# Joining the two halves of an attention output on GpSimd instead of by an accumulating DMA

## Chip, cores, metric

The kernel runs on one core of a Trainium2 chip. The metric is the device time of one execution in microseconds. Engines: TensorE (PE in the profile), VectorE (DVE), ScalarE (ACT), GpSimd (POOL), SyncE (SP, which here only issues DMAs).

## What is computed

One block of a vision model on 48 x 48 = 2304 tokens of 384 channels, all in float32: layer norm, attention with 12 heads of width 32 and a decomposed relative position bias, a projection, then a mixture of 8 experts with two chosen per token. The change touches attention alone:

```python
attn = einsum('bqd,bkd->bqk', q * scale, k)
attn = softmax(attn + bias, axis=-1)      # bias = rel_h + rel_w, from q and two tables
out = einsum('bqk,bkd->bqd', attn, v)     # 12 heads, 2304 queries, 2304 keys
x = x + out @ proj_w + proj_b
```

## The kernel before

The program runs phases one after the other: qkv, tables of the relative bias, attention, projection, gates, experts. TensorE's operands are a rounded float32 format, so each operand is carried as a rounded part ("hi") and the rest ("lo").

**Attention** is built in units. A unit is one tile of 128 keys against a block of 768 queries: 18 tiles x 3 query blocks = 54 units per head, 12 heads, 648 units. Scores lie as keys x queries. For a unit n:
- `scores` (lines 749, 752): four matmuls of 384 columns into one of two bank pairs of `ps_s`; waits for `f_ok`, the second exponential of unit n - 2.
- ScalarE `exps`: the exponential rounded into `p_hi` (line 836, ring of 4) and again in full into `p_f` (line 842, 2 buffers). The second waits until the `low` of unit n - 2 has read its buffer.
- `low` (line 595): `p_lo = p_f - p_hi`. Units with idx % 3 = 2 do it on GpSimd, the others on VectorE.
- `pv` (line 762): four matmuls of 384 columns, `val` against `p_hi` and `p_lo`. `val` has 65 columns: v rounded (32), the rest of v (32) and ones. So the accumulator `ps_o` has 65 rows: 0 to 31 the product with the rounded v, 32 to 63 that with its rest, row 64 the sums of the softmax.
- two matmuls for the row maxima of the next head (line 738, `ps_m`), each reduced by VectorE (line 883) before its bank is used again.

TensorE runs three units ahead with the scores: in its loop over k it issues the scores of unit k + 3, a maximum matmul, `pv` of k, the other maximum matmul. The maxima run 12 units behind a head's start (SHIFT), so the last head has none from k = 12 on. Maxima of a block are negated, transposed on TensorE at k = 32, 50 and 14 (of the next head), copied by ScalarE and go through DRAM (`m_d`) into `query_rest` by `load_max` on SP's queue.

**Leaving a block.** After 18 units ScalarE and VectorE copy half of `ps_o` each into `o_t[g]`, 65 x 768, two buffers (lines 853 and 900). Both wait before that for the buffer's stores of two blocks ago. Then `store` on SP writes rows 0 to 31 to `o_d` in DRAM (line 648) and row 64 to `sums_d`. When the first has landed (`high_out`), GpSimd's `joined` issues a DMA that adds rows 32 to 63 onto it in DRAM (line 708). `joined` stands in GpSimd's order behind the `low` of idx % 18 = 8 of the following block, so the wait for the landing holds up the next `low`. SP's order per head (`rest`): load keys and values of the next head; for each block its `load_rest` (2.2 MB, spread to six variants), `store`, and for blocks 0 and 1 `load_max`; then `load_hi` of the head after next and `load_max` of block 2. One engine's instructions run in their order; the queues of different engines are independent.

Of the kernel before, what the change touches and what calls it, by code (L numbers as in the profile page):

```python
# [21 lines left out]
HEADS = 12  # L22
HD = C // HEADS
TILES = S // P
TB = 384
# [485 lines left out]
def phase_attention(nc, qk_hi_d, qk_lo_d, rel_hi_d, rel_lo_d, v_d, m_d, o_d, sums_d, key_hi0, key_rest0, room):  # L511
# [11 lines left out]
    with ExitStack() as ctx:  # L523
# [19 lines left out]
        neg_m = [sb(f"neg_m{i}", [P, 6]) for i in range(QBLOCKS)]  # L543
        neg_mt = [sb(f"neg_mt{i}", [6, P], F32R) for i in range(QBLOCKS)]
        o_t = [sb(f"o_t{i}", [VW, 2, TB]) for i in range(2)]
        ps_s = ctx.enter_context(nc.psum_tensor("ps_s", [P, 4, 512], F32))
        ps_m = ctx.enter_context(nc.psum_tensor("ps_m", [P, 2, 512], F32))
        ps_o = ctx.enter_context(nc.psum_tensor("ps_o", [P, 2, 512], F32))
# [17 lines left out]
        negt_ok = sem("negt_ok")  # L566
        acc_a = sem("acc_a")
        acc_d = sem("acc_d")
        high_out = [sem(f"high_out{i}") for i in range(2)]
        ot_out = [sem(f"ot_out{i}") for i in range(2)]  # L570
        low_out = [sem(f"low_out{i}") for i in range(2)]
        all_in = sem("all_in")
        block = ctx.enter_context(nc.Block())

# [31 lines left out]
        def _(sp):  # L606
# [36 lines left out]

            def store(h, par, b):
                g = (QBLOCKS * par + b) % 2
                sp.wait_ge(acc_a, QBLOCKS * h + b + 2)
                sp.wait_ge(acc_d, QBLOCKS * h + b + 2)
                sp.dma_start(o_d[bass.ds(h * HD, HD), b * QB:(b + 1) * QB], o_t[g][0:HD, :, :].rearrange("r c n -> r (c n)")).then_inc(high_out[g], 16)
                sp.dma_start(sums_d[bass.ds(h, 1), b * QB:(b + 1) * QB],
                             o_t[g][VW - 1:VW, :, :].rearrange("r c n -> r (c n)")).then_inc(ot_out[g], 16)  # L650

            def rest(h, par):
                sp.wait_ge(pv_ok, UNITS * h + RING)
                load_kv(h + 1, 1 - par)
                for b in range(QBLOCKS):

                    sp.wait_ge(s_ok, UNITS * h + TILES * (b + 1))
                    load_rest(h + 1, b)
                    store(h, par, b)
                    if b < 2:  # L660
                        load_max(h + 1, b)
                if h < HEADS - 2:
                    sp.wait_ge(s_ok, UNITS * (h + 1) + LEAD)
                    load_hi(h + 2, par)
                load_max(h + 1, 2)

            load_hi(0, 0)
            load_kv(0, 0)
# [3 lines left out]
                load_max(0, b)  # L672

            sp.wait_ge(hot_ok, HOT_STEPS)
            sp.wait_ge(s_ok, LEAD)
            load_hi(1, 1)
            load_max(0, 2)
            for h in range(loop_heads):
                rest(h, h % 2)
            rest(HEADS - 2, 0)  # L680

            for g in range(2):
                sp.wait_ge(ot_out[g], 16 * QBLOCKS * OALL_HEADS // 2)
                sp.wait_ge(low_out[g], 16 * QBLOCKS * OALL_HEADS // 2)
            for c in range(KC):
                rows = min(P, OALL_HEADS * HD - c * P)
                sp.dma_start(o_all[0:rows, c, :], o_d[c * P:c * P + rows, :]).then_inc(all_in, 16)
            for b in range(QBLOCKS):
                store(HEADS - 1, 1, b)
            for g in range(2):  # L690
                sp.wait_ge(ot_out[g], 16 * QBLOCKS * HEADS // 2)
                sp.wait_ge(low_out[g], 16 * QBLOCKS * HEADS // 2)
            sp.wait_ge(all_in, 16 * KC)

        @block.gpsimd
        def _(pool):
            pool.memset(ident[:], 0.0).then_inc(ident_ok, 1)
            pool.wait_ge(ident_ok, 1)
            pool.affine_select(out=ident[:], in_=ident[:], compare_op=ALU.not_equal, fill=1.0, base=0,
                               pattern=[[-1, P]], channel_multiplier=1).then_inc(ident_ok, 1)  # L700
            one_hots(pool, key_hi[1], key_rest[1], hot, hot_ok)

            def joined(n):

                h, b = n // QBLOCKS, n % QBLOCKS
                g = n % 2
                pool.wait_ge(high_out[g], 16 * (n // 2) + 16)
                pool.dma_start(o_d[h * HD:(h + 1) * HD, b * QB:(b + 1) * QB], o_t[g][HD:2 * HD, :, :].rearrange("r c n -> r (c n)"),
                               accum_op=ALU.add).then_inc(low_out[g], 16)

            FIRST = 3 * POOL_EVERY
            JOIN = 8

            def head(h, par, last=False):
                for idx in range(FIRST - 1, UNITS + FIRST - 1, POOL_EVERY):
                    if idx < UNITS:
                        low(pool, UNITS * h + idx, par, idx)
                    elif not last:
                        low(pool, UNITS * h + idx, 1 - par, idx - UNITS)
                    n = QBLOCKS * h + idx // TILES - 1  # L720
                    if idx % TILES == JOIN and idx < UNITS and n >= 0:
                        joined(n)

            for idx in range(POOL_EVERY - 1, FIRST - 1, POOL_EVERY):
                low(pool, idx, 0, idx)
            for h in range(loop_heads):
                head(h, h % 2)
            head(HEADS - 2, 0)
            head(HEADS - 1, 1, last=True)
            joined(QBLOCKS * HEADS - 1)  # L730

        @block.tensor
        def _(pe):
# [94 lines left out]
        @block.scalar  # L828
        def _(act):
            def exps(h, par, idx, turn=None):  # L830
                n = UNITS * h + idx
                bank, r = 2 * (idx % 2), (2 * par + idx) % RING
                act.wait_ge(s_ok, n + 1)

                act.wait_ge(pv_ok, n + 1)
                act.activation(p_hi[r][:], ps_s[:, bank:bank + 2, 0:TB], ACT.Exp).then_inc(hi_ok, 1)  # L836
                if turn is not None:
                    act.copy(neg_mt[turn][:], ps_s[0:6, bank, TB:TB + P]).then_inc(negt_ok, 1)

                if UNITS * h + idx >= 2:  # L840
                    act.wait_ge(*(lo_done(h, idx - 2) if idx >= 2 else lo_done(h - 1, idx - 2 + UNITS)))
                act.activation(p_f[idx % 2], ps_s[:, bank:bank + 2, 0:TB], ACT.Exp).then_inc(f_ok, 1)  # L842

            def head(h, par, last=False):
                for k in range(UNITS):
                    if k % TILES == TILES - 1:
                        b = k // TILES
                        g = (QBLOCKS * par + b) % 2
                        act.wait_ge(pv_ok, UNITS * h + k + 1 + RING)
                        if QBLOCKS * h + b >= 2:  # L850
                            act.wait_ge(ot_out[g], 16 * ((QBLOCKS * h + b) // 2))
                            act.wait_ge(low_out[g], 16 * ((QBLOCKS * h + b) // 2))
                        act.copy(o_t[g][:, 0, :], ps_o[0:VW, 0, 0:TB]).then_inc(acc_a, 1)
                    up, idx = unit_at(par, k)
                    if not (last and up != par):
                        exps(h + (up != par), up, idx, turned_at(k, last))

            act.sem_inc(acc_a, 1)
            act.sem_inc(f_ok, 2)
            for b in range(2):  # L860
                act.wait_ge(turned, b + 1)
                act.copy(neg_mt[b][:], ps_o[0:6, b, 0:P]).then_inc(negt_ok, 1)

            act.wait_ge(hot_ok, HOT_STEPS)
            for idx in range(LEAD):
                exps(0, 0, idx)
            for h in range(loop_heads):
                head(h, h % 2)
            head(HEADS - 2, 0)
            head(HEADS - 1, 1, last=True)  # L870

        @block.vector
        def _(dve):
# [17 lines left out]
            def head(h, par, last=False):  # L891
                for k in range(UNITS):
                    if k % TILES == TILES - 1:
                        b = k // TILES
                        g = (QBLOCKS * par + b) % 2
                        dve.wait_ge(pv_ok, UNITS * h + k + 1 + RING)
                        if QBLOCKS * h + b >= 2:
                            dve.wait_ge(ot_out[g], 16 * ((QBLOCKS * h + b) // 2))
                            dve.wait_ge(low_out[g], 16 * ((QBLOCKS * h + b) // 2))
                        dve.tensor_copy(o_t[g][:, 1, :], ps_o[0:VW, 1, 0:TB]).then_inc(acc_d, 1)  # L900
                    tp, s = chunk_at(h, par, k)
                    maxima = not (last and tp != par)
                    number = UNITS * (h + 1) + k - SHIFT
                    if maxima:
                        reduce_half(number, s, 0)
                    up, idx = unit_at(par, k, LOW_LEAD)
                    if not (last and up != par) and idx % POOL_EVERY < POOL_EVERY - 1:
                        low(dve, UNITS * h + k + LOW_LEAD, up, idx)
                    if maxima:
                        reduce_half(number, s, 1)  # L910
                        negated(number, s)

            dve.sem_inc(acc_d, 1)
            dve.sem_inc(pv_ok, RING)
# [962 lines left out]
```

## Time and profile before

| | |
|---|---|
| time, median of 3 runs | 2349.04 us (2347.47 to 2351.94) |
| profiled execution: its time | 2349.04 us |
| its span | 2347.0 us |
| TensorE, matmuls | 2053.8 us busy (88%) |
| VectorE | 1452.2 us (62%) |
| ScalarE | 1501.9 us (64%) |
| GpSimd | 897.8 us (38%) |
| attention | about 340 to 1527 us of the span |

Busy times count instructions of an engine; waits, and the issuing of DMAs, are not in them. An engine's share over the whole span mixes phases with different limits, so the attention stage is looked at by itself below. A row of a timeline has the start in us from the span's start, the duration in us, engine, line, operation, tiles and shapes; in brackets the idle time before it and what ended it. Recorded durations of neighbouring instructions of one engine can overlap a little.

### The profile page before, as it was taken

The page shows a single profiled execution, that of the slowest core. Times are in us where ns is not written, and L with a number is a line of the kernel's source. Part 1 is how long each engine was busy: PE and PEld are TensorE (multiplying, and loading weights), DVE is VectorE, ACT ScalarE, POOL GpSimd, SP SyncE. Part 2 cuts the span into 40 slices and gives each one's busy share as a digit, 9 for nine tenths or more (in the row PEclk, how much of TensorE's full clock was granted, in tenths as well). Part 3 has the DMA queues.
Part 4 walks back from the last instruction along what each step waited for, and adds up shares of the span by engine and source line. Part 5 has one row for each costly group of instructions (what it writes and reads, how often), then busy time and mean ns, then how long its engine had stood idle before and what let it go on. Part 6 is the DMA issues. An engine that isn't in the chain of part 4 may idle for free. (4 is left out here: it accounts for less than half of the span.)

```text
span 2347.0 us, 34179 instructions
## 1 busy us (share of the span) xinstructions
PE 2053.8 (88%) x11132; PEld 1805.1 (77%) x11132; DVE 1452.2 (62%) x2321; ACT 1501.9 (64%) x2533; POOL 897.8 (38%) x609
## 2 busy tenths in 40 slices
PE   7933348999999999999999999975599999999998
PEld 6822227888888888888888888754488888989997
DVE  5654457999999999999999998455523624020000
ACT  3344406888888888888888888812155555555554
POOL 0020032333333333333333333472445656555553
PEclk9955568999999999999999999977599999999999
DMA  6778893465554555545556453253233524221111
GB/s 212 226 165 189 179 179 82 76 117 109 103 115 77 110 109 104 118 82 105 106 104 122 79 112 73 60 173 115 79 104 109 176 68 149 42 41 28 28 31 18
DMA packets 92437, 250.54 MB, mean 107 GB/s; under 512 B 9400, under 2 KB 43672, under 8 KB 86884
## 3 DMA queue, kind: packets, MB, share of 16 engines
q1 hardware_dynamic: 80640, 227.11, 42.2%
q0 software_dynamic: 10672, 20.46, 5.3%
q8 instruction: 101, 1.65, 0.3%
q10 hardware_dynamic: 960, 0.80, 0.1%
q14 instruction: 64, 0.52, 0.1%
HBM read 182.81 MB, written 65.52 MB: 106 GB/s over the span
## 5 line engine op out<-in xcount | busy, mean ns | idle before, releaser
L883 DVE TENSOR_REDUCE mx<-ps_m 128x1 f32<-128x384 f32 x1212 | 642.0, 552 | 100.8 <-PE ps_m L738 95.4
L595 POOL TENSOR_TENSOR p_lo<-p_f,p_hi 128x768 fp32r<-128x768 f32 x216 | 402.7, 1864 | 711.7 <-ACT p_f L842 711.7
L836 ACT ACTIVATE p_hi<-ps_s 128x768 fp32r<-128x768 f32 x648 | 528.7, 816 | 135.8 <-PE ps_s L752 132.3
L842 ACT ACTIVATE p_f<-ps_s 128x768 f32<-128x768 f32 x648 | 525.9, 812 | 12.6 <-POOL p_lo L595 12.5
L738 PE MATMUL ps_m<-key_hi,query_hi 128*128 128x384 f32 x1240 | 420.1, 345 | 51.7 <-DMA query_hi<-rel_hi_d 39.8
L595 DVE TENSOR_TENSOR p_lo<-p_f,p_hi 128x768 fp32r<-128x768 f32 x432 | 426.8, 988 | 36.5 <-ACT p_f L842 35.5
L749 PE MATMUL ps_s<-query_hi,key_hi 128*128 128x384 f32 x1296 | 338.0, 342 | 9.4 <-DMA query_rest<-m_d 7.4
L762 PE MATMUL ps_o<-p_hi,val 128*65 128x384 f32 x1296 | 331.6, 337 | 4.8 <-POOL p_lo L595 4.6
L752 PE MATMUL ps_s<-query_rest,key_rest 121*128 121x384 f32 x1296 | 331.9, 337 | 0.0
L762 PE MATMUL ps_o<-p_lo,val 128*65 128x384 f32 x1296 | 331.2, 337 | 0.0
L738 PEld LDWEIGHTS ps_m<-key_hi,query_hi 128*128 128x128 f32 x1240 | 232.5, 189 | 97.4 <-DMA query_hi<-rel_hi_d 40.1
L1657 POOL TENSOR_TENSOR h_lo<-h_f,h_hi 128x512 fp32r<-128x512 f32 x129 | 185.4, 1437 | 259.0 <-ACT h_hi L1785 256.4
L749 PEld LDWEIGHTS ps_s<-query_hi,key_hi 128*128 128x128 f32 x1296 | 231.5, 189 | 18.7 <-issue 8.3
L1769 ACT COPY z_sb<-ps_z 128x512 f32<-128x512 f32 x129 | 75.7, 587 | 265.2 <-PE ps_z L1711 265.2
L752 PEld LDWEIGHTS ps_s<-query_rest,key_rest 121*128 121x128 f32 x1296 | 237.8, 189 | 0.0
L1711 PE MATMUL ps_z<-w_ring,xg_hi 128*128 x774 | 223.8, 397 | 4.8 <-POOL xg_lo L1653 4.8
L1732 PE MATMUL ps_o<-w_ring,h_hi 128*128 x1032 | 214.5, 350 | 11.6 <-POOL h_lo L1657 11.6
L762 PEld LDWEIGHTS ps_o<-p_lo,val 128*65 128x65 f32 x1296 | 175.2, 135 | 50.6
L762 PEld LDWEIGHTS ps_o<-p_hi,val 128*65 128x65 f32 x1296 | 176.0, 137 | 33.1 <-POOL p_lo L595 8.1
L1732 PEld LDWEIGHTS ps_o<-w_ring,h_hi 128*128 128x128 f32 x1032 | 175.5, 188 | 15.2 <-issue 15.2
L1711 PEld LDWEIGHTS ps_z<-w_ring,xg_hi 128*128 128x128 f32 x774 | 144.7, 189 | 29.0 <-issue 5.2
L469 PE MATMUL ps<-q_sb,tab 96*48 96x192 f32 x288 | 60.3, 365 | 106.5 <-DMA q_sb<-qk_lo_d 64.4
(246 smaller groups left out, 2344.0 us busy)
## 6 DMA issues: line engine op xcount, KB each, us to landing
query_rest<-rel_lo_d SPq DMA_DIRECT2D x36, 864.0 KB
query_rest<-qk_lo_d SPq DMA_DIRECT2D x36, 576.0 KB
query_rest<-qk_hi_d SPq DMA_DIRECT2D x36, 576.0 KB
rel_lo_d<-out_lo SPq DMA_DIRECT2D x6, 1728.0 KB, 32.9
query_hi<-rel_hi_d SPq DMA_DIRECT2D x12, 864.0 KB, 17.2
w_raw__19777<-w_u SPq DMA_DIRECT2D x12, 768.0 KB, 5.8
w_raw__19778<-w_u SPq DMA_DIRECT2D x12, 768.0 KB, 4.3
w_raw__19779<-w_u SPq DMA_DIRECT2D x12, 768.0 KB, 4.5
```

What stands on the lines that cost most here:

```text
L595: engine.tensor_tensor(p_lo[r][:], p_f[idx % 2], p_hi[r][:].bitcast(F32), ALU.subtract).then_inc(lo_done(0, idx)[0], 1)
L738: pe.matmul(ps[:, c, 0:TB], query_hi[tp][:, tile], key_hi[tp][:, keys], start=True, stop=True).then_inc(mm_ok, 1)
L749: pe.matmul(ps_s[:, bank + c, 0:TB], key_hi[par][:, j * P:(j + 1) * P], query_hi[par][:, b * QB + c * TB:b * QB + (c + 1) * TB], start=Tru ...
L752: last = pe.matmul(ps_s[:, bank + c, 0:TB], key_rest[par][:, j * P:(j + 1) * P], query_rest[b][:, j // 3, c * TB:(c + 1) * TB], start=Fals ...
L762: last = pe.matmul(ps_o[0:VW, c, 0:TB], val[par][:, j, :], part[r][:, c, :], start=(j == 0 and part is p_hi), stop=(j == TILES - 1 and par ...
L836: act.activation(p_hi[r][:], ps_s[:, bank:bank + 2, 0:TB], ACT.Exp).then_inc(hi_ok, 1)
L842: act.activation(p_f[idx % 2], ps_s[:, bank:bank + 2, 0:TB], ACT.Exp).then_inc(f_ok, 1)
L883: dve.tensor_reduce(mx[s // TILES][:, s // 3 % 6, col:col + 1], ps_m[:, c, 0:TB], AX.X, ALU.max).then_inc(mx_ok, 1)
L1657: pool.tensor_tensor(h_lo[u % H_RING][:], h_f[u % 2][:], h_hi[u % H_RING][:].bitcast(F32), ALU.subtract).then_inc(hlo_ok, 1)
L1711: last = pe.matmul(ps_z[:, u % 2, :], v[s % 2][:, k, :], moe.ring[:, cols], start=(n == 0), stop=(n == 8))
L1732: last = pe.matmul(ps_o[:, s % 2, 0:C], v[u % H_RING][:, b, :], moe.ring[:, cols], start=(c == 0 and n == 0), stop=(c == CHUNKS - 1 and n ...
L1769: act.copy(z_sb[u % 2][:].rearrange("p b n -> p (b n)"), ps_z[:, u % 2, :]).then_inc(zc_ok, 1)
```

## The change

The rest rows of the output (32 to 63) are no longer added in DRAM. GpSimd copies them to rows 0 to 31 of a new tile `o_low`, adds them to rows 0 to 31 of `o_t` into a new tile `o_s`, and SP stores `o_s` with one plain DMA. GpSimd does this behind the `low` of idx % 18 = 5 of the following block (three units earlier than `joined` before), after waiting for that `low` itself; for the last block at the end. The semaphores `high_out` and `low_out` go; `store` waits for the add (`o_sum`); `ot_out` counts both stores of a buffer and starts at 32. On SP's queue the stores of blocks 0 and 1 come after that block's `load_max`, that of block 2 after `load_hi` and `load_max` of the next head.

```diff
@@ tiles
+        o_low = [sb(f"o_low{i}", [HD, 2, TB]) for i in range(2)]
+        o_s = [sb(f"o_s{i}", [HD, 2, TB]) for i in range(2)]
@@ SP
             def store(h, par, b):
                 g = (QBLOCKS * par + b) % 2
-                sp.wait_ge(acc_a, QBLOCKS * h + b + 2)
-                sp.wait_ge(acc_d, QBLOCKS * h + b + 2)
-                sp.dma_start(o_d[bass.ds(h * HD, HD), b * QB:(b + 1) * QB], o_t[g][0:HD, :, :].rearrange("r c n -> r (c n)")).then_inc(high_out[g], 16)
+                sp.wait_ge(o_sum, QBLOCKS * h + b + 1)
+                sp.dma_start(o_d[bass.ds(h * HD, HD), b * QB:(b + 1) * QB], o_s[g][:].rearrange("r c n -> r (c n)")).then_inc(ot_out[g], 16)
                 sp.dma_start(sums_d[bass.ds(h, 1), b * QB:(b + 1) * QB],
                              o_t[g][VW - 1:VW, :, :].rearrange("r c n -> r (c n)")).then_inc(ot_out[g], 16)

+            def start(h, par, last=False):
+                if not last:
+
+                    sp.wait_ge(s_ok, UNITS * h + LEAD)
+                    load_hi(h + 1, 1 - par)
+                load_max(h, 2)
+
             def rest(h, par):
...
                     load_rest(h + 1, b)
-                    store(h, par, b)
                     if b < 2:
                         load_max(h + 1, b)
-                if h < HEADS - 2:
-                    sp.wait_ge(s_ok, UNITS * (h + 1) + LEAD)
-                    load_hi(h + 2, par)
-                load_max(h + 1, 2)
+                        store(h, par, b)
+                start(h + 1, 1 - par, h == HEADS - 2)
+                store(h, par, 2)
@@ GpSimd
-            def joined(n):
-
-                h, b = n // QBLOCKS, n % QBLOCKS
-                g = n % 2
-                pool.wait_ge(high_out[g], 16 * (n // 2) + 16)
-                pool.dma_start(o_d[h * HD:(h + 1) * HD, b * QB:(b + 1) * QB], o_t[g][HD:2 * HD, :, :].rearrange("r c n -> r (c n)"),
-                               accum_op=ALU.add).then_inc(low_out[g], 16)
+            def joined(h, par, b, last_one):
+
+                g = (QBLOCKS * par + b) % 2
+
+                pool.wait_ge(acc_a, QBLOCKS * h + b + 2)
+                pool.wait_ge(acc_d, QBLOCKS * h + b + 2)
+
+                pool.wait_ge(*lo_done(h + (b == QBLOCKS - 1), (TILES * (b + 1) + 2 * POOL_EVERY - 1) % UNITS) if not last_one else lo_done(h, UNITS - 1))
+                pool.sem_inc(o_go, 1)
+                pool.tensor_copy(o_low[g][:], o_t[g][HD:2 * HD, :, :]).then_inc(low_moved, 1)
+                pool.wait_ge(low_moved, QBLOCKS * h + b + 1)
+                pool.tensor_tensor(o_s[g][:], o_t[g][0:HD, :, :], o_low[g][:], ALU.add).then_inc(o_sum, 1)
...
-                    n = QBLOCKS * h + idx // TILES - 1
-                    if idx % TILES == JOIN and idx < UNITS and n >= 0:
-                        joined(n)
+                    for b in range(QBLOCKS):
+                        if idx == TILES * (b + 1) + 2 * POOL_EVERY - 1:
+                            joined(h, par, b, last and b == QBLOCKS - 1)
...
-            joined(QBLOCKS * HEADS - 1)
@@ ScalarE and VectorE, before the copies into o_t
-                        if QBLOCKS * h + b >= 2:
-                            act.wait_ge(ot_out[g], 16 * ((QBLOCKS * h + b) // 2))
-                            act.wait_ge(low_out[g], 16 * ((QBLOCKS * h + b) // 2))
+                        act.wait_ge(ot_out[g], out_count(h, par, b))
...
+            def out_count(h, par, b):
+                return 32 * ((QBLOCKS * par + b) // 2) + 32 * QBLOCKS * half(h, par) + 32
+
+            def half(h, par):
+                return (h - par) // 2
```

## Rows read from the trace of the kernel before

**Rows 1.** The page, its first line.

```profile
span 2347.0 us, 34179 instructions
```

**Rows 2.** Busy time by stretch, attention: PE, PEld, DVE, ACT, POOL, clock, DMA.

```profile
405.00:1500.00 1095.00, 1081.71 (x6113) 961.45 (x6112) 979.47 (x1651) 943.59 (x1294) 404.70 (x239) 1.00 0.53 102
```

**Rows 3.** Waits from 395 to 1525 us: total, times, longest.

```profile
POOL o_d L708 <- DMA o_d<-o_t: 56.6, 18, 5.4
...
ACT p_f L842 <- POOL p_lo L595: 12.5, 10, 2.2
```

**Rows 4.** Timeline of GpSimd: start, duration, instruction, idle time before.

```profile
1094.44 1.84 POOL L595 TENSOR_TENSOR p_lo<-p_f,p_hi 128x768 fp32r<-128x768 f32 x1 [3.39 <-ACT p_f L842]
...
1101.40 0.78 POOL L708 DMA_DIRECT2D o_d<-o_t  x1 [5.12 <-DMA o_d<-o_t]
...
1101.97 2.07 POOL L595 TENSOR_TENSOR p_lo<-p_f,p_hi 128x768 fp32r<-128x768 f32 x1
...
1106.37 2.00 POOL L595 TENSOR_TENSOR p_lo<-p_f,p_hi 128x768 fp32r<-128x768 f32 x1 [2.33 <-ACT p_f L842]
...
1128.05 1.84 POOL L595 TENSOR_TENSOR p_lo<-p_f,p_hi 128x768 fp32r<-128x768 f32 x1 [3.39 <-ACT p_f L842]
```

**Rows 5.** Timeline, same place: VectorE, ScalarE, TensorE.

```profile
1102.20 2.66 DVE L595 TENSOR_TENSOR p_lo<-p_f,p_hi 128x768 fp32r<-128x768 f32 x1
...
1105.72 0.94 DVE L595 TENSOR_TENSOR p_lo<-p_f,p_hi 128x768 fp32r<-128x768 f32 x1
...
1104.07 0.81 ACT L842 ACTIVATE p_f<-ps_s 128x768 f32<-128x768 f32 x1 [1.71 <-POOL p_lo L595]
...
1105.39 0.44 PE L738 MATMUL ps_m<-key_hi,query_hi 128*128 128x384 f32 x1 [0.38 <-DVE mx L883]
```

**Rows 6.** Timeline of an undisturbed place: GpSimd, VectorE, TensorE, ScalarE.

```profile
1025.08 1.86 POOL L595 TENSOR_TENSOR p_lo<-p_f,p_hi 128x768 fp32r<-128x768 f32 x1 [3.22 <-ACT p_f L842]
...
1030.35 1.84 POOL L595 TENSOR_TENSOR p_lo<-p_f,p_hi 128x768 fp32r<-128x768 f32 x1 [3.41 <-ACT p_f L842]
...
1027.65 0.95 DVE L595 TENSOR_TENSOR p_lo<-p_f,p_hi 128x768 fp32r<-128x768 f32 x1
...
1029.44 0.95 DVE L595 TENSOR_TENSOR p_lo<-p_f,p_hi 128x768 fp32r<-128x768 f32 x1
...
1030.31 1.01 DVE L883 TENSOR_REDUCE mx<-ps_m 128x1 f32<-128x384 f32 x2
...
1031.17 0.34 PE L738 MATMUL ps_m<-key_hi,query_hi 128*128 128x384 f32 x1
...
1032.95 0.81 ACT L842 ACTIVATE p_f<-ps_s 128x768 f32<-128x768 f32 x1
```

**Rows 7.** Groups of GpSimd instructions by form: count, busy us, mean ns.

```profile
L1015 POOL CAST w_ring<-w_raw__19777 128x1536 fp32r<-128x1536 f32 x2 | 2.9, 1468 | 0.0
...
L1340 POOL CAST ones<-ones_raw 128x128 fp32r<-128x128 f32 x1 | 0.3, 302 | 0.0
...
L1346 POOL TENSOR_TENSOR b_lo<-b_raw,b_hi 8x384 fp32r<-8x384 f32 x1 | 1.0, 1022 | 2.4 <-ACT b_hi L1424 2.4
```

**Rows 8.** Timeline in the last head: GpSimd, VectorE, ScalarE.

```profile
1484.45 1.84 POOL L595 TENSOR_TENSOR p_lo<-p_f,p_hi 128x768 fp32r<-128x768 f32 x1 [1.67 <-ACT p_f L842]
...
1481.58 2.36 DVE L595 TENSOR_TENSOR p_lo<-p_f,p_hi 128x768 fp32r<-128x768 f32 x2 [1.85 <-ACT p_f L842]
...
1486.32 0.85 ACT L842 ACTIVATE p_f<-ps_s 128x768 f32<-128x768 f32 x1
```

**Rows 9.** End of attention: timeline; landing times of lines 708 and 648.

```profile
1521.93 0.55 DVE L900 COPY o_t<-ps_o 65x384 f32<-65x384 f32 x1 [3.31 <-PE ps_o L762]
...
1524.58 0.78 POOL L708 DMA_DIRECT2D o_d<-o_t  x1 [3.65 <-DMA o_d<-o_t]
...
DMA to landing us min/median/max: 2.6/2.7/6.0
...
DMA to landing us min/median/max: 1.7/13.3/18.0
```

More of the change, by code:

```diff
@@ L568, in phase_attention @@
         acc_d = sem("acc_d")
-        high_out = [sem(f"high_out{i}") for i in range(2)]
+        o_go = sem("o_go")
+        low_moved = sem("low_moved")
+        o_sum = sem("o_sum")
         ot_out = [sem(f"ot_out{i}") for i in range(2)]
-        low_out = [sem(f"low_out{i}") for i in range(2)]
         all_in = sem("all_in")
@@ L674, in _ @@
             sp.wait_ge(hot_ok, HOT_STEPS)
-            sp.wait_ge(s_ok, LEAD)
-            load_hi(1, 1)
-            load_max(0, 2)
+            start(0, 0)
             for h in range(loop_heads):
@@ L682, in _ @@
             for g in range(2):
-                sp.wait_ge(ot_out[g], 16 * QBLOCKS * OALL_HEADS // 2)
-                sp.wait_ge(low_out[g], 16 * QBLOCKS * OALL_HEADS // 2)
+                sp.wait_ge(ot_out[g], 32 + 32 * QBLOCKS * OALL_HEADS // 2)
             for c in range(KC):
@@ L690, in _ @@
             for g in range(2):
-                sp.wait_ge(ot_out[g], 16 * QBLOCKS * HEADS // 2)
-                sp.wait_ge(low_out[g], 16 * QBLOCKS * HEADS // 2)
+                sp.wait_ge(ot_out[g], 32 + 32 * QBLOCKS * HEADS // 2)
             sp.wait_ge(all_in, 16 * KC)
@@ L696, in _ @@
         def _(pool):
+            for g in range(2):
+                pool.sem_inc(ot_out[g], 32)
             pool.memset(ident[:], 0.0).then_inc(ident_ok, 1)
@@ L701, in _ @@
             one_hots(pool, key_hi[1], key_rest[1], hot, hot_ok)
-            def joined(n):
-                h, b = n // QBLOCKS, n % QBLOCKS
-                g = n % 2
-                pool.wait_ge(high_out[g], 16 * (n // 2) + 16)
-                pool.dma_start(o_d[h * HD:(h + 1) * HD, b * QB:(b + 1) * QB], o_t[g][HD:2 * HD, :, :].rearrange("r c n -> r (c n)"),
-                               accum_op=ALU.add).then_inc(low_out[g], 16)
+            def joined(h, par, b, last_one):
[7 more added lines that the diff above has]
+                pool.tensor_tensor(o_s[g][:], o_t[g][0:HD, :, :], o_low[g][:], ALU.add).then_inc(o_sum, 1)
             FIRST = 3 * POOL_EVERY
-            JOIN = 8
             def head(h, par, last=False):
@@ L896, in head @@
                         dve.wait_ge(pv_ok, UNITS * h + k + 1 + RING)
-                        if QBLOCKS * h + b >= 2:
-                            dve.wait_ge(ot_out[g], 16 * ((QBLOCKS * h + b) // 2))
-                            dve.wait_ge(low_out[g], 16 * ((QBLOCKS * h + b) // 2))
+                        dve.wait_ge(ot_out[g], out_count(h, par, b))
                         dve.tensor_copy(o_t[g][:, 1, :], ps_o[0:VW, 1, 0:TB]).then_inc(acc_d, 1)
@@ L911, in head, with out_count, half @@
                         negated(number, s)
+            def out_count(h, par, b):
+                return 32 * ((QBLOCKS * par + b) // 2) + 32 * QBLOCKS * half(h, par) + 32
+            def half(h, par):
+                return (h - par) // 2
             dve.sem_inc(acc_d, 1)
```

## The prediction

> **What bounds the kernel now.** I read the page for the span, then the busy time by stretch, the waits of the attention stage, the timelines of GpSimd, VectorE, ScalarE and TensorE around a `joined`, and last the by-form groups of GpSimd. The profiled execution is the median run: 2349.04 us, of which 2347.0 are span [rows 1] and 2.0 lie around it, and the sum below is made against it.
>
> In the steady part of attention TensorE is busy 1081.7 of 1095 us at full clock, VectorE 979.5, ScalarE 943.6, GpSimd only 404.7 [rows 2]. So TensorE sets the pace: a unit is 10 matmuls of 384 columns, and three units take 5.23 us. GpSimd has one `low` of 1.84 us in every three units and 3.39 us free before the next [rows 4], which makes the 5.23. Its work is late only where it waits in `joined` for the landing of the upper half: 56.6 us in 18 waits; behind these ScalarE's second exponential waited 12.5 us for GpSimd's `low`, in 10 places [rows 3].
>
> One of the ten shows what such a wait does [rows 4, 5]: GpSimd sat 5.12 us, issued its DMA at 1101.40, and started the next `low` at 1101.97, to 1104.04. ScalarE lost 1.71 us there. From this block's `low` to that of the next it is 33.61 us (1094.44 to 1128.05), while two undisturbed blocks before it took 64.09 (1030.35 [rows 6] to 1094.44), 32.05 each. So 1.56 us of the 1.71 went to the end. Over all ten: 12.5 x 1.56/1.71 = 11.4 us. That is what there is to gain.
>
> The same rows show something that matters more. VectorE's `low`, usually 0.95 us [rows 6], is written down at 1102.20 with 2.66 us: it ends at 1104.86, which is 0.82 after GpSimd's `low` ended. The reverse, in the same rows: GpSimd's `low` of 1106.37 took 2.00 and ended at 1108.37, which is 1.71 after VectorE's `low` (1105.72, 0.94 us) ended. These two subtractions, each reading two SBUF tiles, do not run side by side; the second waits for the first.
>
> **The change, part by part.**
>
> *Removed: the accumulating DMA and the wait for the landing.* 36 issues of 0.78 us on GpSimd, and the ten stalls. The issues cost nothing now: where the landing is in time, the next `low` starts 5.23 us after the last as everywhere. The stalls give back 11.4 us (bounds: 10, if part of the lateness was already in the block; 12.5, the whole ScalarE wait).
>
> *Moved: the stores on SP's queue.* The store of blocks 0 and 1 goes behind `load_max`, that of block 2 behind the next head's `load_hi` and `load_max`. What is late next is only the release of `o_t`: the store of block 2 now goes out about when the transposed maxima of k = 14 are there, and ScalarE and VectorE want that buffer at k = 35; 18 units x 1.744 = 31 us. The longest store to landing was 18.0 us [rows 9]. Nothing; if it failed, both copies would wait, TensorE behind them. Behind SP's stores stand only loads that are wanted much later, and a store is two short issues, as before.
>
> *Added: copy and add on GpSimd, 36 times, behind the `low` of idx % 18 = 5.* That `low` needed no such work behind it before. The copy: no 32x768 copy is in the trace. GpSimd's casts took 1468 ns for 1536 elements per partition and 302 for 128 [rows 7], 0.83 ns per element, so 0.83 us for 768. Ends: 0.74 (half of 1468) and 1.84 (as the subtraction). I take 0.83, one input being nearer a cast. The add is two inputs, 768 elements per partition: 1.84 us, or 1.71 if it was held before its start. Fewer partitions don't help: 8x384 took 1022 ns [rows 7], about half of 128x768.
>
> By length alone it fits: the `low` ends at 1026.94 [rows 6]; with 0.1 us for each wait the copy runs from 1027.05 to 1027.88 and the add from 1028.0 to 1029.84, before 1030.35. But VectorE has two `low`s in just this stretch, at 1027.65 and 1029.44 [rows 6]. With the exclusion seen in [rows 4, 5]:
> - first VectorE `low`: held until 1027.88, ends 1028.70 instead of 1028.60;
> - add: asked for at 1028.0, held until 1028.70, ends 1030.41;
> - second VectorE `low`: asked for at 1029.5, held until 1030.41, ends 1031.23 instead of 1030.39: 0.84 late;
> - GpSimd's next `low`: behind that, ends 1032.94 instead of 1032.19. ScalarE needs it at 1032.95 [rows 6]: just in time.
>
> What is late then is the maximum behind the second `low`. In [rows 5] TensorE's `ps_m` matmul started 0.53 us after VectorE's held `low` ended (1105.39 against 1104.86). So here it starts at 1031.76 instead of 1031.17 [rows 6]: 0.59 us lost by the engine that sets the pace. Of the 0.84 us, 0.25 is thus the slack between the two engines. I take 0.6. Heads 0 to 10 have 33 such joins: 19.8 us. Bounds per join: 0.4 (if VectorE's idle time takes more: 115.5 us in 1095 [rows 2] is 0.55 per cycle of 5.23) to 0.8 (copy of 1.0 us), 13 to 26 us. A copy of 1.84 us would push everything behind it 1.0 further, 1.6 per join, 53 us; that end I count with rival C, outside the range.
>
> The trace has no GpSimd operation on only 32 partitions beside a VectorE `low`, and that is the open point: does it exclude the other engine at all? The Trainium skill, SBUF — State Buffer, section SBUF: two separate sides, says that the SBUF port pair shared by the two engines is an exclusive lock, held for the full instruction, and that the loser blocks fully. By this rule the join excludes VectorE as a 128-partition `low` does and the sum is 2361.4; a lock by partition would give rival A's 2338.6.
>
> *The last head.* Its blocks 0 and 1 join where there are no maxima left; and VectorE's two `low`s stand directly behind GpSimd's (1481.58, 2.36 us for both, so the first ends near 1483.0) [rows 8]. The copy, held until then, would end at 1483.7, the second VectorE `low` at 1484.5, the add at 1486.2; GpSimd's next `low` would end at 1487.9 instead of 1486.29 or, behind one more VectorE `low`, at 1488.7. ScalarE wants it at 1486.32 [rows 8]. 1.6 to 2.4 late, ScalarE having no idle time there: 2 us each, 4 in all.
>
> *The end of attention.* Before: copies end at 1522.48, GpSimd's DMA goes out at 1524.58 and lands 2.7 us on [rows 9], 1527.3. After: copy and add, 0.1 + 0.83 + 0.1 + 1.84, to 1525.4, and one plain DMA, 1.7 us at best [rows 9]: 1527.1 or a little later. Zero, within 0.3.
>
> Sum: -11.4 + 19.8 + 4 + 0 = +12.4 us; 2349.0 + 12.4 = 2361.4. With the bounds: -12.5 + 13 + 3 = +4 to -10 + 26 + 5 = +21; 2353 to 2370.
>
> **The rivals.** A. No exclusion for 32 partitions, or enough slack behind it: the stalls go and the join fits by its length. Only the last head's `low` is 0.5 late twice: -11.4 + 1 = -10.4, 2338.6. For it: 3.39 us are free and 2.8 are needed. Against it: VectorE's `low` of 2.66 us. It decides if a join costs under 0.07 us.
> B. VectorE's slack takes half of it: a join costs 0.07 to 0.35 us; -11.4 + 33 x 0.21 + 3 = -1.5, 2347.5; no measurable change. For it: VectorE's 0.55 us of idle per cycle; against it: the maxima wait in pairs, so the idle time comes behind the loss.
> C. GpSimd keeps the port when the add ends: its next `low` is already released at 1030.35, and VectorE's second `low` is held until 1032.1, 2.5 late. About 2.2 us per join: 33 x 2.2 + 5 - 11.4 = +66, 2415. The slow copy above gives about 53 + 5 - 11 = +47, 2396. Against C: VectorE has been asking since 1029.5, and in [rows 4, 5] each side got its turn.
> D. The change does not remove the stall: the wait moves to the copies of `o_t`. That would be rows of ScalarE or VectorE waiting for a DMA, cost up to 11.4 and give the forecast plus that, 2373; 31 us of lead against 18 speak against it.
>
> **How the numbers follow.** The forecast 0.60, A 0.20, B 0.13, C 0.04, D 0.03. The measurement of this kernel tells about 0.2% (4.7 us) from no change. The forecast's own range is 2353 to 2370. 8 in 10 have to include most of A, because its 0.20 and the tails leave too much out: 2338 to 2371. Faster by over 0.2%: 0.20; within: 0.15; slower: 0.65.
>
> **What would show it.** Right: ScalarE's 12.5 us of waits for GpSimd's `low` gone in heads 0 to 10, no GpSimd wait for a DMA; copy near 0.83 us; the add stretched above 1.84 (it starts at once and is held); once per block a VectorE `low` of about 1.7 us instead of 0.95, and behind it a TensorE wait of 0.4 to 0.7 us for `mx`, a block 0.6 us longer than 32.05. Wrong: VectorE's `low`s stay at 0.95 beside the add (A); a `low` of 2.5 or more (C); the `mx` waits under 0.3 us (B); waits of the `o_t` copies for DMA (D).

## The result, and the profile after

| | before | after |
|---|---|---|
| median | 2350.49 us | 2443.58 us (2442.36 to 2445.06, 4 runs) |
| ratio | | 1.0397, 95% interval 1.0379 to 1.0416 |
| span of the profiled execution | 2347.0 us | 2442.2 us |
| first to last copy into `o_t` | 1120.1 us | 1214.1 us |

The change makes the kernel 4.0% slower, 93 us. The direction was the one forecast (2361), the size far outside the range. By the spans it is 95.2 us. The last row of the table (VectorE's copies, start to start) has 94.0 of them; the first copy into `o_t` stands 3.1 us later (404.9 against 401.8), before any join, and in the kernels below it stands anywhere from 399.4 to 405.3, so these 3.1 us are not put down to the joins; from the last copy to the next phase it is 5.7 us (1619.03 to 1624.69) instead of 7.2.

The waits of the attention stage after the change (total, times, longest):

```profile
PEld ps_m L748 <- DVE mx L897: 106.5, 68, 2.7
...
PE ps_m L748 <- DVE mx L897: 81.5, 66, 2.3
ACT p_f L852 <- DVE p_lo L598: 60.0, 33, 1.8
...
POOL o_low L719 <- POOL p_lo L598: 9.2, 35, 0.6
...
ACT p_f L852 <- POOL p_lo L598: 2.8, 2, 1.4
```

The 12.5 us of [rows 3] are 2.8 (two waits, both in the last head), and no GpSimd row waits for a DMA: what the change was to remove is gone. In its place ScalarE waits 33 times for VectorE's `low`, and TensorE for the maxima. One of the 33 places, GpSimd (answers to [rows 4, 6]):

```profile
1043.94 1.86 POOL L598 TENSOR_TENSOR p_lo<-p_f,p_hi 128x768 fp32r<-128x768 f32 x1 [3.22 <-ACT p_f L852]
1046.06 0.81 POOL L719 COPY o_low<-o_t 32x768 f32<-32x768 f32 x1 [0.25 <-POOL p_lo L598]
1046.95 2.43 POOL L721 TENSOR_TENSOR o_s<-o_t,o_low 32x768 f32<-32x768 f32 x1
1049.35 1.82 POOL L598 TENSOR_TENSOR p_lo<-p_f,p_hi 128x768 fp32r<-128x768 f32 x1
...
1078.62 1.86 POOL L598 TENSOR_TENSOR p_lo<-p_f,p_hi 128x768 fp32r<-128x768 f32 x1 [3.21 <-ACT p_f L852]
```

VectorE in the same place (answers to [rows 5, 6]):

```profile
1046.51 1.18 DVE L598 TENSOR_TENSOR p_lo<-p_f,p_hi 128x768 fp32r<-128x768 f32 x1
1047.61 1.01 DVE L897 TENSOR_REDUCE mx<-ps_m 128x1 f32<-128x384 f32 x2
1048.54 3.44 DVE L598 TENSOR_TENSOR p_lo<-p_f,p_hi 128x768 fp32r<-128x768 f32 x1
1051.90 1.64 DVE L897 TENSOR_REDUCE mx<-ps_m 128x1 f32<-128x384 f32 x3
```

And TensorE and ScalarE:

```profile
1052.50 0.44 PE L748 MATMUL ps_m<-key_hi,query_hi 128*128 128x384 f32 x1 [2.28 <-DVE mx L897]
...
1052.02 0.81 ACT L852 ACTIVATE p_f<-ps_s 128x768 f32<-128x768 f32 x1 [1.82 <-DVE p_lo L598]
```

Read it as four steps. The copy holds VectorE's first `low` (1.18 us, not 0.95). That `low` ends at 1047.69 and the add, already asked for at 1046.95, ends 1.69 us later, at 1049.38. VectorE's second `low` is asked for at 1048.54. It does not get its turn at 1049.38: GpSimd's next `low`, whose input ScalarE had finished at 1049.1, starts at once, ends at 1051.17, and VectorE's ends 0.81 us behind that, at 1051.98, 2.5 us late. TensorE waits 2.28 us for the maximum behind it, and the block from `low` to `low` takes 34.68 us (1043.94 to 1078.62) instead of 32.05. The second `low`'s record is 3.43 to 3.45 us at each of the 33 joins of heads 0 to 10; at the last head's two, where it is asked for later, it is 2.87.

There is a second loss that no wait shows. Nine of the 32 distances between these 33 joins are 36.2 to 36.6 us instead of 34.7. One of them begins at 1078.62, and there TensorE, after its wait, is slow for a while, matmuls of 0.52 us instead of 0.34:

```profile
1087.17 0.44 PE L748 MATMUL ps_m<-key_hi,query_hi 128*128 128x384 f32 x1 [2.27 <-DVE mx L897]
...
1089.45 0.52 PE L748 MATMUL ps_m<-key_hi,query_hi 128*128 128x384 f32 x1
...
1091.05 0.52 PE L748 MATMUL ps_m<-key_hi,query_hi 128*128 128x384 f32 x1
...
1092.32 0.33 PE L748 MATMUL ps_m<-key_hi,query_hi 128*128 128x384 f32 x1
```

By stretch (us; PE, PEld, DVE, ACT, POOL busy; granted clock; DMA share; GB/s), against 1.00 in [rows 2]:

```profile
1089.00:1090.00 1.00, 1.00 (x5) 0.91 (x4) 0.95 (x2) 0.86 (x2) 0.00 (x0) 0.50 0.00 0
1090.00:1091.00 1.00, 1.00 (x4) 1.00 (x4) 0.56 (x1) 0.00 (x0) 0.00 (x0) 0.50 0.00 0
...
1092.00:1093.00 1.00, 1.00 (x7) 0.96 (x6) 1.00 (x3) 0.80 (x2) 0.12 (x1) 1.00 0.00 0
```

The granted clock fell to 0.50, that is from 2.4 to 1.2 GHz, for 3.4 us, behind a wait of 2.27 us. This happens ten times in attention, each time behind one of the 33 waits, at a price of about 1.56 us each (36.23 - 34.67). In the kernel before it happened nowhere between 405 and 1500 us.

### The profile page after: what moved, and what is told of

Read it like the earlier page. It is cut to its first block and busy times, and to the rows that moved or that the text cites. A ratio compares the mean times of both kernels' runs of the same rounds, so it can differ in the third digit from the quotient of the medians.

```text
span 2442.2 us, 34255 instructions
## 1 busy us (share of the span) xinstructions
PE 2083.4 (85%) x11132; PEld 1821.8 (75%) x11132; DVE 1536.9 (63%) x2321; ACT 1505.6 (62%) x2533; POOL 984.6 (40%) x645
## 5 line engine op out<-in xcount | busy, mean ns | idle before, releaser
L598 POOL TENSOR_TENSOR p_lo<-p_f,p_hi 128x768 fp32r<-128x768 f32 x216 | 397.8, 1842 | 764.9 <-ACT p_f L852 764.9
L748 PE MATMUL ps_m<-key_hi,query_hi 128*128 128x384 f32 x1240 | 430.7, 354 | 122.4 <-DVE mx L897 81.5
L598 DVE TENSOR_TENSOR p_lo<-p_f,p_hi 128x768 fp32r<-128x768 f32 x432 | 508.5, 1177 | 37.6 <-ACT p_f L852 36.6
L759 PE MATMUL ps_s<-query_hi,key_hi 128*128 128x384 f32 x1296 | 341.6, 345 | 11.4 <-DMA query_rest<-m_d 9.3
L1797 ACT ACTIVATE h_f<-ps_h,b_sb 128x128 f32<-128x128 f32 x516 | 147.8, 369 | 6.3 <-issue 0.8
```

The costliest lines, as they stand in the source:

```text
L598: engine.tensor_tensor(p_lo[r][:], p_f[idx % 2], p_hi[r][:].bitcast(F32), ALU.subtract).then_inc(lo_done(0, idx)[0], 1)
L748: pe.matmul(ps[:, c, 0:TB], query_hi[tp][:, tile], key_hi[tp][:, keys], start=True, stop=True).then_inc(mm_ok, 1)
L759: pe.matmul(ps_s[:, bank + c, 0:TB], key_hi[par][:, j * P:(j + 1) * P], query_hi[par][:, b * QB + c * TB:b * QB + (c + 1) * TB], start=Tru ...
L1797: last = act.activation(h_f[u % 2][:, b, :], ps_h[:, u % 2, b, :], ACT.Gelu, bias=bias)
```

## The experiments

Two theories of the 2.6 us. **H**: GpSimd keeps VectorE out from one of its instructions, here the add, into the next when the next is ready at the end of the first (rival C of the prediction); a moment in which GpSimd waits lets VectorE in. **R**: what the join adds is costly by itself, whatever stands between, or any released work of GpSimd goes first.

**gap.** One wait more, behind the add:

```diff
                 pool.tensor_tensor(o_s[g][:], o_t[g][0:HD, :, :], o_low[g][:], ALU.add).then_inc(o_sum, 1)
+                pool.wait_ge(o_sum, QBLOCKS * h + b + 1)
```

> The changed kernel with one more wait: GpSimd waits for the end of its own add before it goes on to the next low. Theory H (GpSimd keeps the shared port from one instruction to the next when the next one is ready, so VectorE's low is held through add and low, 3.44 us): the wait opens a gap of 0.1 to 0.3 us, VectorE's low gets its turn there and takes about 1.7 us; a join costs 0.5 to 0.8 us instead of 2.62, TensorE's clock no longer drops once per head; 2356 to 2366 us in all. Rival R (the join itself, or any released GpSimd work, keeps VectorE out whatever lies between): 3.44 us and 2443 us as they are.

Measured: 2368.47 us, ratio to before 1.0075 (1.0058 to 1.0092): 75 us less than the change as it was, from a wait. GpSimd, VectorE and TensorE:

```profile
1036.75 2.43 POOL L721 TENSOR_TENSOR o_s<-o_t,o_low 32x768 f32<-32x768 f32 x1
1039.26 2.43 POOL L598 TENSOR_TENSOR p_lo<-p_f,p_hi 128x768 fp32r<-128x768 f32 x1
...
1038.34 1.66 DVE L598 TENSOR_TENSOR p_lo<-p_f,p_hi 128x768 fp32r<-128x768 f32 x1
...
1040.53 0.44 PE L749 MATMUL ps_m<-key_hi,query_hi 128*128 128x384 f32 x1 [0.50 <-DVE mx L898]
```

The add ends at 1039.18 and the next `low` is on record 0.08 us later. In these 0.08 us VectorE got its turn: it ends at 1040.00, 0.82 behind the add, and now it is GpSimd's `low` that is drawn out, 2.43 us. The clock does not drop in heads 0 to 10; in the last head it does once, at 1530.5, behind a TensorE wait of 1.82 us. At this place H holds and R falls. The time is 2.5 us above the range given for it: a block takes 32.87 us, a join 0.82 and not 0.5 to 0.8.

**nojoin.** Copy and add left out:

```diff
-                pool.tensor_copy(o_low[g][:], o_t[g][HD:2 * HD, :, :]).then_inc(low_moved, 1)
-                pool.wait_ge(low_moved, QBLOCKS * h + b + 1)
-                pool.tensor_tensor(o_s[g][:], o_t[g][0:HD, :, :], o_low[g][:], ALU.add).then_inc(o_sum, 1)
+                pool.sem_inc(o_sum, 1)
@@ store
-                sp.dma_start(o_d[...], o_s[g][:]...).then_inc(ot_out[g], 16)
+                sp.dma_start(o_d[...], o_t[g][0:HD, :, :]...).then_inc(ot_out[g], 16)
```

> The changed kernel without GpSimd's copy and add: SP stores rows 0 to 31 of o_t as they are, so the rest rows are left out of the output; waits, counts and the order of the stores stay. Every theory: VectorE's lows all near 0.95, blocks of 32.05 us, no clock drops, the ten stalls of the kernel before gone: 2350.5 - 11.4 = 2339 us. If it stays above 2345, the moved stores or the first stage cost something that was not seen.

Measured: 2333.54 us, 0.9923 (0.9906 to 0.994). From first to last copy of `o_t` 1109.0 us against 1120.1: 11.1 us, the stalls alone (the sum had 11.4). The stores' new places cost nothing. The median is 5.5 us below the 2339 expected and 17.1 below the kernel before. Of the 17.1, attention has the 11.1 and the way from the last copy to the next phase 4.2 (2.94 us instead of 7.17); the rest is not attributed. Against this kernel the join adds 1214.1 - 1109.0 = 105.1 us.

**join14.** The kernel before, its DMA later:

```diff
-            JOIN = 8
+            JOIN = 14
```

> The kernel before with its accumulating DMA standing two GpSimd lows later (idx % 18 = 14 instead of 8), 10.5 us further from the store. If the ten stalls came only from a landing (up to 18 us from the issue) that was not there yet, they all go, at no cost on any engine: 2339 us. If the issue of the DMA itself cost something, or the late release of o_t stalls its copies: no gain or slower, 2350 or more.

Measured: 2337.1 us, 0.995 (0.9933 to 0.9966), and 1108.9 us from first to last copy. The only wait left for a landing is at the very end of attention:

```profile
L708 POOL DMA_DIRECT2D o_d<-o_t x36: 764/772/1007, 424.0 to 1511.0; - x36
its engine sat idle before it (us, times) until:
  DMA o_d<-o_t: 3.6, 1
```

Before, 56.6 us in 18 waits [rows 3]. The same gain was to be had by moving one number, with the accumulating DMA in place: its issue, 0.77 us, does not hold VectorE. Of the kernels here that compute everything, this is the fastest.

**split.** The add in halves, with waits:

```diff
-                pool.tensor_tensor(o_s[g][:], o_t[g][0:HD, :, :], o_low[g][:], ALU.add).then_inc(o_sum, 1)
+                for c in range(2):
+                    pool.tensor_tensor(o_s[g][:, c, :], o_t[g][0:HD, c, :], o_low[g][:, c, :], ALU.add).then_inc(o_half, 1)
+                    pool.wait_ge(o_half, 2 * (QBLOCKS * h + b) + c + 1)
+                pool.sem_inc(o_sum, 1)
```

> The changed kernel with the add cut in two by columns (384 each) and a wait for its end behind each half. H: VectorE's low waits for one half at most and takes 0.95 to 1.3 us; GpSimd's next low is later by about 1 us, some of which ScalarE sees; 2343 to 2356 us, better than one add with a wait. R: two more instructions and still VectorE held; 2443 us or more.

Measured: 2356.35 us, 1.0022 (1.0013 to 1.0032), 0.35 us above what was expected. GpSimd, then VectorE, then ScalarE:

```profile
1061.30 3.40 POOL L723 TENSOR_TENSOR o_s<-o_t,o_low 32x384 f32<-32x384 f32 x2
1064.88 1.84 POOL L599 TENSOR_TENSOR p_lo<-p_f,p_hi 128x768 fp32r<-128x768 f32 x1 [0.18 <-POOL o_s L723]
...
1062.89 0.94 DVE L599 TENSOR_TENSOR p_lo<-p_f,p_hi 128x768 fp32r<-128x768 f32 x1
...
1066.76 0.81 ACT L856 ACTIVATE p_f<-ps_s 128x768 f32<-128x768 f32 x1 [0.42 <-POOL p_lo L599]
```

VectorE's second `low` is back at 0.94. The two halves of the add give way to it, 3.40 us for both, and now the path runs over GpSimd: its `low` starts at 1064.88 and ScalarE waits for it (18.4 us in 35 waits). A join costs 0.4 us (blocks of 32.45). Here smaller pieces with waits moved the loss to the other engine and shrank it.

**apart.** Copy behind one `low`, add directly behind the next:

```diff
+            def moved(h, par, b, last_one):
...
+                pool.wait_ge(*lo_done(h + (b == QBLOCKS - 1), (TILES * (b + 1) + POOL_EVERY - 1) % UNITS) if not last_one else lo_done(h, UNITS - 1))
+                pool.tensor_copy(o_low[g][:], o_t[g][HD:2 * HD, :, :]).then_inc(low_moved, 1)
+                pool.wait_ge(low_moved, QBLOCKS * h + b + 1)
...
             def joined(h, par, b, last_one):
                 g = (QBLOCKS * par + b) % 2
                 pool.tensor_tensor(o_s[g][:], o_t[g][0:HD, :, :], o_low[g][:], ALU.add).then_inc(o_sum, 1)
...
+                        if idx == TILES * (b + 1) + POOL_EVERY - 1:
+                            moved(h, par, b, last and b == QBLOCKS - 1)
                         if idx == TILES * (b + 1) + 2 * POOL_EVERY - 1:
                             joined(h, par, b, last and b == QBLOCKS - 1)
```

> The changed kernel with copy and add parted: the copy (and the wait for its end) stands behind the low of idx % 18 = 2, the add directly behind the low of idx % 18 = 5, 1.6 us before the next low is released, so that nothing follows the add at once. H (VectorE is kept out only while GpSimd goes from one instruction into the next): VectorE's first low of that cycle waits for the add alone, about 1.9 to 2.1 us instead of 0.95, no low above 2.3; a block 0.8 to 1.3 us longer than 32.05; 2366 to 2385 us, no clock drops. R (the 32-partition add beside VectorE's low is the costly thing, wherever it stands): lows of 3.4 us and 2430 us or more.

Measured: 2376.42 us, 1.0113 (1.0097 to 1.013), in H's range. GpSimd, then VectorE:

```profile
1039.59 1.83 POOL L720 TENSOR_TENSOR o_s<-o_t,o_low 32x768 f32<-32x768 f32 x1
1043.16 2.58 POOL L598 TENSOR_TENSOR p_lo<-p_f,p_hi 128x768 fp32r<-128x768 f32 x1 [1.74 <-ACT p_f L853]
...
1040.27 1.97 DVE L598 TENSOR_TENSOR p_lo<-p_f,p_hi 128x768 fp32r<-128x768 f32 x1
```

The same add, with no wait behind it but with nothing ready either, holds VectorE until its own end (1041.42) and no longer: 1042.24, 0.82 behind. A block takes 33.11 us. So it is not the added wait of `gap` that lets VectorE in, but that GpSimd has nothing to go on with.

Two things in the last head of this run went against what was expected of it: two of VectorE's `low`s took 4.24 and 4.23 us, not under 2.3, and the clock dropped once, at 1535.3. The place of the first, GpSimd, then VectorE:

```profile
1499.15 1.84 POOL L598 TENSOR_TENSOR p_lo<-p_f,p_hi 128x768 fp32r<-128x768 f32 x1 [0.95 <-ACT p_f L853]
1500.96 2.56 POOL L720 TENSOR_TENSOR o_s<-o_t,o_low 32x768 f32<-32x768 f32 x1
1503.49 1.81 POOL L598 TENSOR_TENSOR p_lo<-p_f,p_hi 128x768 fp32r<-128x768 f32 x1
...
1500.45 1.37 DVE L598 TENSOR_TENSOR p_lo<-p_f,p_hi 128x768 fp32r<-128x768 f32 x1 [1.43 <-ACT p_f L853]
...
1501.88 4.24 DVE L598 TENSOR_TENSOR p_lo<-p_f,p_hi 128x768 fp32r<-128x768 f32 x1
```

GpSimd goes twice from one instruction straight into the next. From its `low` (to 1501.00) into the add VectorE does get its turn: it ends at 1501.82, 0.82 behind the `low`, and the add is drawn out to 2.56. From the add (to 1503.52) into the next `low` VectorE is kept out until 1506.12. Both happen again 28.6 us later. So H holds for the way from the add into the `low`, and not for any two GpSimd instructions in direct succession.

**copyonly.** The add left out, the copy kept (`pool.sem_inc(o_sum, 1)` in its place, the store from `o_t` as in nojoin).

> The changed kernel without the add (the rest rows are left out of the output; SP stores rows 0 to 31 of o_t). H: only VectorE's first low is held, 1.18 us instead of 0.95, nothing of GpSimd's next low moves; 0 to 0.3 us per block, 2335 to 2347 us. R (the copy carries part of the 2.6 us): above 2350.

Measured: 2340.75 us, 0.9952 (0.9936 to 0.9968). VectorE's first `low` takes 1.18 us, a block 32.12 to 32.23 (one 32.51): the copy's part is 0.1 us per join, 3 to 5 us of the 105.

**fill.** A memset of about the add's length, which reads nothing, in place of the add:

```diff
-                pool.tensor_tensor(o_s[g][:], o_t[g][0:HD, :, :], o_low[g][:], ALU.add).then_inc(o_sum, 1)
+                pool.memset(o_z[:], 0.0).then_inc(o_sum, 1)
```

> The changed kernel with the add replaced by a memset of 32x1536, 1.4 us long, that reads nothing (the rest rows are left out of the output; SP stores rows 0 to 31 of o_t). If only a GpSimd instruction that reads SBUF excludes VectorE's low: memset 1.4 us, VectorE's second low 0.95, as without the add, 2335 to 2347 us. If a write excludes it too: memset drawn out to about 1.9 us, VectorE's second low 1.5 to 1.7 us, 2350 to 2365 us.

Measured: 2340.38 us, 0.9955 (0.9939 to 0.9972), the same as with no add at all. GpSimd and VectorE:

```profile
1055.45 1.38 POOL L721 MEMSET o_z<- 32x1536 f32 x1
...
1055.02 1.18 DVE L598 TENSOR_TENSOR p_lo<-p_f,p_hi 128x768 fp32r<-128x768 f32 x1
1057.06 0.94 DVE L598 TENSOR_TENSOR p_lo<-p_f,p_hi 128x768 fp32r<-128x768 f32 x1
```

The memset ran beside VectorE's subtraction (which itself waited only for the copy) and neither was drawn out.

## Why the prediction was wrong

*The stalls, -11.4.* Right: 11.1 by nojoin and 11.2 by join14.

*The moved stores, 0.* Right, by nojoin.

*Copy 0.83, add 1.84 or held.* Right: 0.81; the last add, with VectorE idle, took 1.79 and the others 2.43 with the wait for VectorE's first `low` in it. "Does it exclude the other engine at all?" with 32 partitions: it does, so rival A falls. The Trainium skill, SBUF — State Buffer, section SBUF: two separate sides, has the lock held for the full instruction; the trace agrees, 0.82 us from the add's end to the end of VectorE's `low` in gap and in apart. The same section of the Trainium skill limits the contention of a VectorE instruction with two SBUF inputs to GpSimd operations that read SBUF, and the trace of fill agrees, 1.38 us beside 1.18.

*The order at the end of the add: the step that failed.* The prediction said of the second VectorE `low` "held until 1030.41" and of GpSimd's next `low` "behind that". It was the other way, rival C, which got a chance of 0.04 because "VectorE has been asking since 1029.5, and in [rows 4, 5] each side got its turn". The rows quoted could not carry this: in [rows 4] GpSimd sat idle 2.33 us behind the `low` that had held VectorE, so there was no next instruction to go first. A case with two GpSimd instructions back to back beside a waiting VectorE instruction was not among the rows read. The trace of the kernel before has four, behind attention, and they would have spoken for the forecast. One of them, two additions of GpSimd in direct succession and a subtraction of VectorE:

```profile
1546.32 2.61 POOL L1101 TENSOR_TENSOR x<-x,p_b 128x1152 f32<-128x1152 f32 x1
...
1548.89 3.77 POOL L1101 TENSOR_TENSOR x<-x,p_b 128x1152 f32<-128x1152 f32 x1
...
1547.52 2.63 DVE L1157 TENSOR_TENSOR o_lo<-o_f,o_hi 128x1152 fp32r<-128x1152 f32 x1 [1.22 <-ACT o_hi L1149]
```

The first addition ends at 1548.93, VectorE at 1550.15, and the second addition takes 3.77 us instead of 2.61: VectorE got its turn between them. So neither who asks first nor whether GpSimd's next instruction is ready decides by itself. What the places have in common is the first of the two instructions: behind the add on 32 partitions VectorE was kept out 37 times of 37 (35 in the changed kernel, 2 in apart), and behind one on 128 partitions it got its turn, 2 times of 2 in apart and 4 of 4 in the kernel before. No run changes the number of partitions alone, so that it is this number stays a guess. With VectorE's turn forced (gap) the forecast's mechanism is what the trace shows, and its time, 2368.5, is 7 us from the 2361.4.

*The price.* What was added against nojoin is 105.1 us. 33 joins x 2.62 (34.67 - 32.05) = 86.5. Ten drops of the clock x 1.56 = 15.6. The rest, 3.0, is the last head's two joins, forecast at 4 (there gap, with VectorE let in, lost more: 5.7, a drop of the clock included). Then 105.1 - 11.1 = 94.0, with 3.1 before the first join and -1.5 behind the last: 95.6, against spans 95.2 apart. Rival C's 66 was low by 0.42 per join (14 us) and by the clock (16 us), which no step had.

*0.6 per join even with the right order.* gap: 0.82. I took 0.59 of wait; the first `low` came 0.23 late instead of 0.1, as GpSimd's copy started 0.25 us after its own `low` and not 0.1, and the matmul after the wait took 0.44 us on record instead of 0.34. Each is 0.1.

*The end, 0 within 0.3.* -1.5 us. Copy and add took the time forecast: the store was issued at 1622.45, 2.9 us behind the copies, and the next phase began 2.2 us later, at 1624.69. Before, the accumulating DMA landed at 1527.3 as forecast, but the next phase began only at 1529.1, and these 1.8 us behind the landing were not in the sum.

Left open: what lets VectorE in behind one GpSimd instruction and not behind another; why ten of the 33 equal waits were followed by a lower clock and the others not; and whether in the kernels whose TensorE waits in heads 0 to 10 were 0.7 us and shorter (gap, split, apart, join14) the clock stayed up there because of the length of the wait alone. In the last head gap, split and apart had two waits each of 1.8 to 2.1 us, and each time the second was followed by a drop and the first was not.

## What to carry to other kernels

Before giving GpSimd more work beside a VectorE that also reads two SBUF tiles, lay both engines' timelines side by side: GpSimd's idle time is not free where VectorE works in it, and a join that fits by its length can cost a multiple of it. Where VectorE is on the path, look at what it does between two SBUF-reading GpSimd instructions in direct succession: it can be kept out through both, as behind the 32-partition add here, or get its turn. Where it is kept out, a wait for the first one's end is cheap to try: here it cost 0.08 us per join and gave back 75. And where a stall comes from a consumer placed too near a DMA, first move the consumer (one number, 0.5% here) before changing how the work is done.

## What the runs showed of the hardware that was not expected

- GpSimd goes from its 32-partition add straight into the 128-partition `low`, and a VectorE subtraction that has been waiting since 0.84 us before the add's end stays out through both: 3.44 us instead of 0.95, 33 times of 33. A gap of 0.08 us is enough to change that (gap: 1.66).
- Behind a 128-partition instruction of GpSimd VectorE got its turn though GpSimd's next followed directly: 1.37 us in apart, with the add drawn out to 2.56.
- A GpSimd memset of 1.38 us does not hold such a VectorE instruction (fill), nor does the issue of an accumulating DMA, 0.77 us: in the kernel before the `low` at 547.62, beside the issue of 547.39 to 548.17, took 0.95. Once, at 421.91 in that kernel, a `low` that was asked for 0.45 us before the end of an issue, with GpSimd's `low` directly behind, was kept out until that `low` had ended, 3.13 us.
- A TensorE wait of 2.3 us, with the engine busy all around it, was followed in 10 of 33 cases by 3.4 us at a granted clock of 0.50; one of 1.82 us, in gap, as well.
